# Attention scores from a high and a low tile of 128 rows instead of a swapped copy of the keys

## The edit

The high parts of q and k go to one tile of 128 rows and the low parts to another, one instruction each for both heads. A head's scores are three products over its 64 rows (hi·hi, hi·lo, lo·hi), the two heads' matmuls alternating; lo·lo is left out. The scores of both heads are issued together, once both exponentials of the step before are done. The swap DMAs and their semaphores are gone; the later loads on the same queue no longer wait for each step's low part.

```diff
-        qk = sb("qk", [P, NQK, 2, 2 * S], F32R)
-        kB = sb("kB", [P, NQK, 2, S], F32R)
+        qkhi = sb("qkhi", [P, NQK, 2 * S], F32R)
+        qklo = sb("qklo", [P, NQK, 2 * S], F32R)
...
-
-                sp.wait_ge(proj_lo, s + 1)
-                sp.dma_start(kB[0:N, s % NQK].bitcast(F32), qk[N:P, s % NQK, :, S:2 * S].bitcast(F32)).then_inc(swapped[s % NQK], 16)
-                sp.dma_start(kB[N:P, s % NQK].bitcast(F32), qk[0:N, s % NQK, :, S:2 * S].bitcast(F32)).then_inc(swapped[s % NQK], 16)
+                if s == 1:
+                    sp.wait_ge(proj_lo, 2)
...
-                for hh in range(2):
-                    r = slice(hh * N, (hh + 1) * N)
-                    last = nc.scalar.activation(qk[r, s % NQK, hh], proj_bank(s)[r, :], ACT.Copy)
-                last.then_inc(proj_hi, 1)
+                nc.scalar.activation(qkhi[:, s % NQK], proj_bank(s)[:, :], ACT.Copy).then_inc(proj_hi, 1)
...
-            def scores(u):
-                s, hh = u // 2, u % 2
-                if hh == 0:
-                    pe.wait_ge(proj_lo, s + 1)
-                    pe.wait_ge(swapped[s % NQK], 32 * (s // NQK + 1))
-                if u >= 2:
-                    pe.wait_ge(exp_ready, u - 1)
+            def scores(s):
+
+                pe.wait_ge(proj_lo, s + 1)
+                if s >= 1:
+                    pe.wait_ge(exp_ready, 2 * s)
                 for t in range(QT):
-                    lhs = qk[:, s % NQK, hh, t * P:(t + 1) * P]
-                    dst = bank_scores[u % 2][:, t * S:(t + 1) * S]
-                    nc.tensor.matmul(dst, lhs, qk[:, s % NQK, hh, S:2 * S], start=True, stop=False)
-                    last = nc.tensor.matmul(dst, lhs, kB[:, s % NQK, hh], start=False, stop=True)
-                last.then_inc(scores_ready, 1)
+                    for n, (q, k) in enumerate(((qkhi, qkhi), (qkhi, qklo), (qklo, qkhi))):
+                        for hh in range(2):
+                            r = slice(hh * N, (hh + 1) * N)
+                            last = nc.tensor.matmul(bank_scores[hh][:, t * S:(t + 1) * S],
+                                                    q[r, s % NQK, t * P:(t + 1) * P], k[r, s % NQK, S:2 * S],
+                                                    start=(n == 0), stop=(n == 2))
+                            if t == QT - 1 and n == 2:
+                                last.then_inc(scores_ready, 1)
...
-                if i < UNITS:
-                    scores(i)
+                if i % 2 == 0 and i // 2 < STEPS:
+                    scores(i // 2)
...
-                for hh in range(2):
-                    r, o = slice(hh * N, (hh + 1) * N), slice((1 - hh) * N, (2 - hh) * N)
-                    last = nc.vector.tensor_tensor(qk[o, s % NQK, hh], proj_bank(s)[r, :], qk[r, s % NQK, hh].bitcast(F32),
-                                                   ALU.subtract)
-                last.then_inc(proj_lo, 1)
+                nc.vector.tensor_tensor(qklo[:, s % NQK], proj_bank(s)[:, :], qkhi[:, s % NQK].bitcast(F32),
+                                        ALU.subtract).then_inc(proj_lo, 1)
```

More of the change, by code:

```diff
@@ L189, in decoder_layer @@
         proj_lo = sem("proj_lo")
-        swapped = [sem(f"swapped{n}") for n in range(NQK)]
         scores_ready = sem("scores_ready")
```

## The computation

```python
proj = jnp.einsum('bpv,havn->bhapn', layernorm(x), w_qkv)
q, k, v = proj[:, :, 0], proj[:, :, 1], proj[:, :, 2]
scores = jnp.einsum('bhqn,bhkn->bhqk', q, k) / sqrt(64)
attn = softmax(scores)
x = x + concat(attn @ v) @ w_o      # then the cross step and the experts
```

## The kernel as it stood

| what | value |
|---|---|
| median of 3 runs | 193.92 us (193.87 to 198.83) |
| profiled execution: own time, span | 195.7 us, 193.6 us |
| TensorE busy | 158.1 us (82%) |
| VectorE busy | 156.7 us (81%) |
| ScalarE busy | 126.3 us (65%) |
| VectorE busy from 60 to 70 us | 9.64 of 10 us |
| ScalarE L412, the high part: 32 instructions | 588 ns each |
| TensorE L625, second score matmul: 64 records | 293 ns each |
| kB<-qk DMAs | 32, 2.4 us from issue to landing |

### Its profile

The page is one execution under the profiler, slowest core; times in us unless marked ns, Lnnn a source line. Parts: engine busy times, 40 slices in busy tenths (PEclk is TensorE's granted clock), DMA queues, the critical chain, the costliest instruction groups (busy, mean ns, idle before and its releaser), DMA issues.

```text
span 193.6 us, 3460 instructions
## 1 busy us (share of the span) xinstructions
PE 158.1 (82%) x1129; PEld 134.4 (69%) x1129; DVE 156.7 (81%) x380; ACT 126.3 (65%) x320; POOL 62.5 (32%) x73
## 2 busy tenths in 40 slices
PE   0449959998888988685699998795789999999991
PEld 0338748786766766554498774692789999999990
DVE  1678988999899999979988986567982799977871
ACT  3385857998747878579375651998871239786830
POOL 1300477056374355304430100100750232642251
PEclk9999988999999999999999999999696999999999
DMA  5936962564333644220202000000000000000000
GB/s 142 226 64 175 257 147 74 118 164 109 92 86 97 163 111 110 54 56 0 54 3 54 3 0 0 2 3 0 3 0 3 0 0 3 0 0 3 27 0 27
DMA packets 20080, 11.77 MB, mean 61 GB/s; under 512 B 7736, under 2 KB 19040, under 8 KB 20064
## 3 DMA queue, kind: packets, MB, share of 16 engines
q1 hardware_dynamic: 19792, 11.44, 24.8%
q10 hardware_dynamic: 272, 0.13, 0.2%
HBM read 7.11 MB, written 0.26 MB: 38 GB/s over the span
## 4 chain that ended last, share of the span: by engine, by line
DVE 43%; PE 38%; issue 7%; ACT 7%; POOL 2%; DMA 1%; POOLq 0%; ACTq 0%; DVEq 0%
DVE probs L991 10%; DVE qk L977 8%; DVE nmax L983 8%; PE bank L579 8%; PE bank L580 7%; PE bank L581 7%; PE bank L724 2%; ACT qk L412 2%; PE bank L651 2%; DVE idx L1030 2%; DMA xr<-x 1%; PE bank L756 1%; DVE oT L999 1%; DVE rden L988 1%; PE bank L574 1%
## 5 line engine op out<-in xcount | busy, mean ns | idle before, releaser
L420 ACT ACTIVATE probs<-bank,nmax 128x256 f32<-128x256 f32 x64 | 29.8, 473 | 18.4 <-DVE nmax L983 18.3
L478 ACT ACTIVATE wqkv<-bank,b1s 128x256 f32<-128x256 f32 x64 | 26.4, 487 | 12.6 <-PE bank L581 12.3
L991 DVE TENSOR_SCALAR probs<-probs,rden 128x256 f32<-128x256 f32 x64 | 27.8, 477 | 1.1
L1140 DVE TENSOR_TENSOR wlo<-wqkv,whi 128x512 fp32r<-128x512 f32 x32 | 24.8, 792 | 2.7 <-ACT whi L486 2.5
L983 DVE TENSOR_REDUCE nmax<-bank 128x2 f32<-128x512 f32 x32 | 22.0, 687 | 3.9 <-PE bank L625 3.5
L977 DVE TENSOR_TENSOR qk<-bank,qk 64x512 fp32r<-64x512 f32 x32 | 22.0, 688 | 1.9 <-ACT qk L412 1.1
L349 POOL TENSOR_TENSOR probs<-probs,oT 128x256 f32<-128x256 f32 x16 | 16.1, 1008 | 21.8 <-DVE oT L1155 19.1
L412 ACT ACTIVATE qk<-bank 64x512 fp32r<-64x512 f32 x32 | 18.8, 588 | 5.6 <-PE bank L581 5.4
L637 PE MATMUL bank<-ident,probs 128*128 128x128 f32 x128 | 20.8, 286 | 1.4 <-DVE probs L991 1.1
L428 ACT ACTIVATE probsT<-bank 128x512 f32<-128x512 f32 x32 | 19.2, 601 | 2.3 <-PE bank L637 2.0
L637 PEld LDWEIGHTS bank<-ident,probs 128*128 128x128 f32 x128 | 14.5, 144 | 8.5 <-issue 4.8
(11 more groups left out here) (128 smaller groups left out, 410.8 us busy)
## 6 DMA issues: line engine op xcount, KB each, us to landing
kB<-qk SPq DMA_DIRECT2D x32, 128.0 KB, 2.4
wraw<-L_ffn_W SPq DMA_DIRECT2D x16, 256.0 KB, 3.2
wqkv<-L_attn_w_qkv SPq DMA_DIRECT2D x4, 256.0 KB, 4.8
wqkv<-L_attn_w_qkv SPq DMA_DIRECT2D x4, 128.0 KB, 3.5
wo<-L_attn_w_o SPq DMA_DIRECT2D x1, 512.0 KB, 5.5
ctx_sb<-ctx SPq DMA_DIRECT2D x1, 512.0 KB, 4.3
out<-xr SPq DMA_DIRECT2D x2, 128.0 KB, 1.8
xr<-x ACTq DMA_DIRECT2D x1, 128.0 KB, 3.1
```

The lines of the kernel that those rows point to most:

```text
L420: last = nc.scalar.activation(probs[:, u % NP, t], bank_scores[u % 2][:, t * S:(t + 1) * S], ACT.Exp, bias=nmax[:, u, t:t + 1], accum_out= ...
L478: last = nc.scalar.activation(hidden_full(n)[:, i], ring(n)[:, i * S:(i + 1) * S], ACT.Gelu, bias=b1s[:, 2 * c + i:2 * c + i + 1])
L991: last = nc.vector.tensor_scalar(probs[:, u % NP, t], probs[:, u % NP, t], rden[:, u, t:t + 1], None, ALU.mult)
L1140: nc.vector.tensor_tensor(hidden_half(wlo, n), hidden_full(n), hidden_half(whi, n).bitcast(F32), ALU.subtract).then_inc(h_lo, 1)
```

## Timing with the edit

Change in run time: +1.8%.

The changed kernel takes 197.69 us (median of 4 runs, 196.79 to 200.01). The comparison with the kernel before gives a ratio of 1.018, 95% interval 1.0116 to 1.0244: slower by 1.2 to 2.4%. The time lies outside the predicted range of 184.5 to 196.5 us. Single executions of either kernel scatter by several us, because the stretches at half clock fall at different places from one to the next; the ratio leaves out the disturbed ones.

A forecast was written before the change was run, and what follows sets the result against it. VectorE bounds attention before the change, a 4.85 us ring through the scores after it; some 12 steps give 4 us, the opening about 1, taken as about 4.5 off 193.9 us: 189.5 us, range 184.5 to 196.5.

The forecast's parts named there:

- The sum: Whole kernel: about 4 us from steady attention steps and about 1 us from the opening, taken as about 4.5 us gone.
- late steps carry other work: Late attention steps: the reason given for taking about 4.5 us off in all, with no size of its own.
- the 4 us for twelve steps at 0.34 us each: Steady attention steps: each closes 0.34 us under today's 5.19 us, over some 12 steps 4 us.
- The ring: Attention step: even maximum, normalisation, low part, odd maximum, exponential, scores, back to even maximum; closes at 4.85 us against 5.19.
- The overlap: Score matmuls: the two heads' 64 rows run side by side, so twelve matmuls cost six places, 0.72 us.
- The rival of the prediction: Score matmuls: the heads' run one after the other, ring 5.45 us, kernel about 197 us, or 199 with GpSimd slowing VectorE.
- The 1 us forecast for the opening: Opening, ahead of the third projection: one subtraction and one copy fewer in series give about 1 us more.

## Afterwards

### Why the prediction was wrong

The forecast was 189.5 us, 4.4 us faster; the kernel takes 197.7 us and is 1.8% slower (1.2 to 2.4%).

**Main cause: half the clock where TensorE is the bound.** In the profile of the changed kernel TensorE's granted clock is 0.50 (1.2 GHz) from 93 to 103 us, where in that of before it is 1.00 (2.4 GHz). From the row maximum of unit 24 to that of unit 28 the changed kernel took 20.61 us. The same order of work took 16.04 to 16.07 us in three other executions in which the clock was at 1.00 there: with the loads at their old pace, with the last step's scores head by head, and with that and 20 extra matmuls in TensorE's idle stretches. The half clock thus cost 4.5 us, all the gain that was forecast. The last of the three ran within 0.1 us of the changed kernel up to unit 24, and its profiled execution took 190.3 us. The sum took the clock for a constant and priced the stretch behind 84 us at nothing; that is the first step that failed. It was put as "late steps carry other work", but there TensorE carries the chain, and its work takes twice as long at half clock (a matmul of the aggregates every 0.21 us instead of 0.11). The second step that failed is the 4 us for twelve steps at 0.34 us each: at equal clock the whole change is worth about 1.3 us at most (below), so some 3 us or more of the 8.2 us between forecast and result are this term's and the last step's, and the rest goes with the clock.

For the timed runs the mean granted clock says the same. Three of the changed kernel's four runs have 0.956 and took 196.79 to 197.74 us, the fourth has 0.940 and took 200.01 us. In later comparisons the kernel before had 0.956 twice, and took 197.68 and 197.78 us, and 0.940 twice, at 200.22 and 200.85 us; at 0.981 or 0.982 it took 193.56 to 194.12 us. So at an equal mean clock the two kernels take nearly the same time, and the 1.8% is a lower clock. Whether the new order brings the clock down is not shown: all four runs of the changed kernel have 0.956 or less, of 26 later runs of the kernel before only five, but its near relatives reached 0.982 too. Nor is it shown that the fall near 93 us belongs to every timed run: with the loads at their old pace the mean clock was 0.957 with no fall there.

Before 130 us the clock fell at 26, 27, 78.6, 93, 96.8 and 98.7 us among the eight traces of the two kernels and their variants. The Trainium skill, "TensorE: Matmul & The Clock Gate", section "What's actually happening", says that "the default state is throttled, and activity releases the throttle", and that the monitor's rhythm does not start with the kernel, so the same kernel changes clock at other places from run to run. The traces agree on the second, by these places; on the first only in part, since the changed kernel's clock fell in the middle of TensorE's work and stayed down for 10.2 us of nearly unbroken work. What was not shown is why the fall came at 93 us in the changed kernel: in front of it TensorE was idle for 1.24 us (85.94 to 87.18) and 1.69 us (90.12 to 91.81), but with the same two idle stretches two other executions kept the clock up, and so did the kernel before, where TensorE was busy for only 2.6 of the 4 us from 92 to 96 us.

**The ring was right.** It was said that the scores of a pair now wait for the odd unit's exponential, and that this closes a ring of 4.85 us per step, not the full 0.69 us saved on VectorE. Measured: 4.79 to 4.80 us in four steps on end where GpSimd rests, VectorE idle for about 1.1 us in each. Its terms were off by up to 0.2 us and partly cancel: 2.61 us up to the end of the odd maximum (2.80 forecast), 1.05 for the exponential (1.03), 1.13 from there to the next maximum (1.02, of which 0.3 for drain and semaphores had no row behind it).

**The overlap was right.** Matmuls of two heads on different 64 rows were expected to run side by side; a pair goes every 0.12 us. Issued head by head, the same matmuls keep TensorE busy 10.0 us in 10, the step grows to 5.19 to 5.37 us and the kernel takes 206.9 us (ratio 1.063). The rival of the prediction, serial matmuls and 197 us, comes near the measured time by accident: its cause is not there. The Trainium skill, "TensorEngine Tiling (Array Packing)", section "Key Properties", says that different tiles can load weights and multiply in parallel; the trace agrees.

**The size of the steady gain was too large.** Twelve steps were to give 0.34 us each. Only the steps with GpSimd at rest are 4.79 us; those beside its splitting of expert weights take 5.5 to 7.0 us, since two normalisations that take 0.61 us by themselves take 0.93 to 2.00 us beside it, and they stand in the ring. The freed loads let GpSimd split without a pause up to 50 us. The timeline of the changed kernel, beside GpSimd's splitting and without it:

```profile
40.21 1.88 DVE L983 TENSOR_SCALAR probs<-probs,rden 128x256 f32<-128x256 f32 x2
...
67.64 0.61 DVE L983 TENSOR_SCALAR probs<-probs,rden 128x256 f32<-128x256 f32 x2
```

In the kernel before GpSimd pauses, and several such pairs in this part take 0.62 us:

```profile
42.02 0.62 DVE L991 TENSOR_SCALAR probs<-probs,rden 128x256 f32<-128x256 f32 x2
```

By the Trainium skill, "SBUF — State Buffer", section "SBUF: two separate sides", the pair of ports that VectorE and GpSimd share is an exclusive lock for some of VectorE's instructions; the trace agrees that VectorE is held up, 1.88 against 0.61 us, and cannot show that it is the lock. Putting the loads back to their old pace did not help: from unit 2 to unit 20 it took 52.0 us against 50.6.

Of the lead of 3.33 us at unit 24, much is not the change's, but that of a half-clock stretch of 3.4 us at 27 us which the profile of before has and that of the changed kernel has not. Two pairs of traces have such a stretch in both kernels, at the same place and of the same length, and the programs of each pair differ up to unit 24 by the change alone. With 3.4 us at 27 us (the kernel before, and the changed one with extra matmuls further on) the lead is 87.24 - 85.38 = 1.86 us. With 6.8 us at 26 us (the kernel before with extra matmuls, and the changed one with the last step's scores head by head) it is 0.07 us:

```profile
86.30 0.69 DVE L991 TENSOR_REDUCE nmax<-bank 128x2 f32<-128x512 f32 x1 [1.43 <-PE bank L625]
```

```profile
86.23 0.69 DVE L989 TENSOR_REDUCE nmax<-bank 128x2 f32<-128x512 f32 x1 [1.97 <-PE bank L617]
```

In both pairs the changed kernel loses beside GpSimd what it gains behind it: from unit 2 to unit 12 it takes 1.1 and 1.8 us longer (32.93 against 31.80, 33.81 against 32.04), from unit 12 to unit 20 it is 2.1 and 1.5 us faster (19.17 or 19.18 against 21.30 and 20.62). The 1 us forecast for the opening is 0.5 and 0.0 us at unit 2.

**A second cost was missed: the pairing in the last step.** A pair was taken to wait only for the ring. In the last step the odd unit's maximum stands on VectorE behind the residual of the cross step, and the whole pair waits for it: unit 28 to unit 30 takes 6.91 to 6.92 us in every trace with the pair, 4.96 us before, both at full clock. With the last step's scores issued head by head it took 5.78 us, which shows 1.1 us of the 1.95. The other 0.8 us lies ahead of the odd maximum: the residual starts 1.99 us behind the row maximum of unit 28, with the split as with the pair, and 1.24 us behind it in the kernel before (first before, then after):

```profile
105.90 0.42 DVE L1066 TENSOR_TENSOR xr<-bank,xr 128x256 f32<-128x256 f32 x1 [0.55 <-PE bank L724]
```

```profile
106.51 0.42 DVE L1058 TENSOR_TENSOR xr<-bank,xr 128x256 f32<-128x256 f32 x1 [1.30 <-PE bank L719]
```

**What the change is worth at equal clock.** The lead at unit 24 of 1.86 us, plus 1.37 us up to unit 28 (16.05 against 17.42), less 1.95 us in the last step is 1.3 us. With the lead of 0.07 us of the second pair of traces the same sum is -0.5 us. By these traces the change is worth about 1.3 us at most, and perhaps nothing. The changed kernel with extra matmuls has a ratio to before of 0.992 (0.987 to 0.998), that is 1.5 us. But the kernel before with the same extra matmuls also has 0.993 (0.988 to 0.998), at 193.8 us; against that one the change brings nothing that the intervals can show.

### What to carry to other kernels

Before a gain on VectorE is booked to the end, name for every stretch the engine that will carry the chain once it is gained; where that is TensorE, give the range room for 10 us at half clock, 4.5 us here. Two matmuls of 64 rows on different halves of the array took 0.12 us together when issued in turn and 0.24 us when not, but whoever issues them in pairs makes both heads wait for the later one: split the pair where one of the two stands behind foreign work. Compare two traces at marks with the granted clock beside them, and more than one pair of traces: here the lead at one mark was 3.33, 1.86 or 0.07 us, by the half-clock stretches ahead of it and by which pair was taken.

### What was not expected of the hardware

- The clock can fall while TensorE is at work: in the changed kernel at 93.0 us, after it had been busy since 91.8 us; in the one with extra matmuls at 98.7 us, with TensorE idle for only 0.25 us since 94 us. With 64-row matmuls head by head it fell at 96.8 us, at the end of 2.05 us of idle time. It then stayed at 0.50 for 10.2, 3.4 and 13.7 us with TensorE busy nearly all the time.
- Extra matmuls whose results nobody reads, 20 of them in about 2.8 us of TensorE's idle time, cost nothing that a trace shows (unit 24 to unit 28 is 17.42 us with and without them in the kernel before) and went with a time 0.2 to 1.2% lower in that kernel too.
